# LayerNorm sums in two column tiles of 64, with mean and variance written to both partition halves

**Trace summary.** How to read it: one execution, slowest core, us unless ns; L and a number is a source line. 1 busy time by engine, 2 the same in 40 slices (tenths; PEclk the granted TensorE clock), 3 DMA queues, 4 the chain that set the end, 5 groups by cost and what they waited for, 6 DMA issues and landing times.

```text
span 1021.5 us, 17224 instructions; the slowest of 8 cores (989.5 to 1021.5 us)
## 1 busy us (share of the span) xinstructions
PE 898.6 (88%) x5988; PEld 374.3 (37%) x5988; DVE 501.0 (49%) x635; ACT 624.0 (61%) x489; POOL 405.7 (40%) x385
## 2 busy tenths in 40 slices
PE   4999896978596899987989999989999999999993
PEld 1534342323132333432333333333444444444441
DVE  2177665566884643455483321426524244732125
ACT  0698996968386698996976877677677110021000
POOL 2000016678936599998450160006205204407002
PEclk9999998989798899998989999999999999999997
DMA  9986997988458987785111133311211641224212
GB/s 189 174 225 193 266 183 190 291 250 252 112 161 259 310 219 198 214 235 126 42 42 36 49 126 123 104 42 42 62 52 53 226 124 63 77 68 139 89 42 83
DMA packets 56211, 146.35 MB, mean 143 GB/s; under 512 B 6720, under 2 KB 15040, under 8 KB 54464
## 3 DMA queue, kind: packets, MB, share of 16 engines
q1 hardware_dynamic: 43776, 119.02, 37.9%
q0 software_dynamic: 11776, 25.17, 13.4%
q10 hardware_dynamic: 576, 1.05, 0.3%
HBM read 138.92 MB, written 18.87 MB: 154 GB/s over the span
## 4 chain that ended last, share of the span: by engine, by line
PE 50%; ACT 15%; DVE 13%; DMA 10%; issue 9%; POOL 1%; SPq 1%; DVEq 0%; ACTq 0%; POOLq 0%
PE gps L683 16%; PE gps L669 15%; ACT Pst L833 8%; ACT Tst L815 6%; PE spsP L727 4%; PE gps L637 4%; PE pvO L754 4%; DVE QT L929 3%; DMA qld<-w1P 2%; PE spsP L735 2%; DMA qin<-w1P 2%; DMA wk_bf<-wkP 2%; DMA qin<-w2P 2%; DVE den_sb L859 2%; DMA w1q<-qout 2%
## 5 line engine op out<-in xcount | busy, mean ns | idle before, releaser
L815 ACT ACTIVATE Tst<-spsP 128x1024 f32<-128x1024 f32 x288 | 280.5, 1023 | 104.2 <-PE spsP L727 74.0
L833 ACT ACTIVATE Pst<-Tst,cm 128x3072 bf16<-128x3072 f32 x96 | 274.0, 2854 | 12.6 <-ACT Tst L815 0.9
L669 PE MATMUL gps<-QT,ring 128*128 128x512 bf16 x1024 | 238.9, 389 | 23.1 <-DVE hT L983 11.3
L683 PE MATMUL gps<-hT,ring 128*128 128x512 bf16 x1024 | 228.7, 380 | 6.8 <-DVE hT L983 2.6
L669 PEld LDWEIGHTS gps<-QT,ring 128*128 128x128 fp8e4 x1024 | 97.9, 99 | 155.7 <-issue 50.5
L683 PEld LDWEIGHTS gps<-hT,ring 128*128 128x128 fp8e4 x1024 | 97.0, 98 | 131.6 <-issue 20.0
L727 PE MATMUL spsP<-QT,KT 64*128 64x512 bf16 x576 | 107.8, 393 | 41.9 <-ACT Tst L815 38.0
L983 DVE TENSOR_SCALAR hT<-gps,b_sb 128x512 bf16<-128x512 f32 x77 | 56.9, 748 | 162.7 <-PE gps L669 162.3
L754 PE MATMUL pvO<-Pst,Vv 128*32 128x512 bf16 x1152 | 105.4, 396 | 5.1 <-DVE QT L863 5.1
L798 ACT ACTIVATE hT<-gps,b_sb 128x512 bf16<-128x512 f32 x51 | 34.9, 685 | 120.7 <-PE gps L669 120.7
L481 POOL TENSOR_SCALAR qld<-qld,lim,nlim 128x1024 f32<-128x1024 f32 x64 | 80.5, 1258 | 44.3 <-DMA qld<-w1P 30.6
(11 more groups left out here) (82 smaller groups left out, 728.9 us busy)
## 6 DMA issues: line engine op xcount, KB each, us to landing
qin<-w1P SPq DMA_DIRECT2D x32, 512.0 KB, 6.4
qld<-w1P SPq DMA_DIRECT2D x32, 512.0 KB, 5.5
qin<-w2P SPq DMA_DIRECT2D x32, 512.0 KB, 8.3
ring<-w1q SPq DMA_DIRECT2D x64, 256.0 KB, 2.7
qld<-w2P SPq DMA_DIRECT2D x32, 512.0 KB, 4.8
ring<-w2q SPq DMA_DIRECT2D x64, 256.0 KB, 2.8
ring<-wob SPq DMA_DIRECT2D x32, 256.0 KB, 5.9
xb<-xP POOLq DMA_DIRECT2D x5, 1024.0 KB, 28.1
```

Source lines behind the costliest of these rows:

```text
L669: mm = tensor.matmul(out[:, :], weight(tile, (fc % 2) * 8 + dc), QT_r[:, k, dc, :], start=(dc == 0), stop=(dc == DCH - 1))
L683: mm = tensor.matmul(out[:, :], weight(tile, fc % 16), hT[:, fc * 512:(fc + 1) * 512], start=(fc == 0), stop=(fc == NFC - 1))
L815: scalar.activation(Tst[:, (T % 3) * 1024:(T % 3 + 1) * 1024], spsP[T % 2][:, :], AF.Tanh, scale=1.0 / 240.0).then_inc(sem["tanh"], 1)
L833: scalar.activation(Pst[c % 2][:, :], Tst[:, :], AF.Exp, bias=cm30[:, :], scale=30.0).then_inc(sem["expd"], 1)
```

**Starting point.**

| what | value |
|---|---|
| time, median of 3 runs | 1026.28 us (1024.47 to 1030.57) |
| the profiled execution's own time | 1023.05 us |
| its span, slowest core (2) | 1021.5 us |
| spans of the cores | 989.5 to 1021.5 us |
| TensorE matmul busy | 898.6 us (88%) |
| VectorE / ScalarE / GpSimd busy | 501.0 / 624.0 / 405.7 us |
| chain that ended last | PE 50%, ACT 15%, DVE 13%, DMA 10%, issue 9% |

**Reference program.**

```python
k, v = x @ Wk.T, x @ Wv.T                    # 4 key/value heads of 64, 16 query heads
s = 30 * tanh((q @ k.T) / 8 / 30)            # window of 1024 keys, causal
x = layernorm(x + softmax(s) @ v @ Wo.T)     # (x - mean) / sqrt(var + 1e-5)
Wq1, Wq2 = ternary(W1), ternary(W2)          # clip(round(W / (mean|W| + 1e-5)), -1, 1)
h = relu(x @ Wq1.T + b1)                     # 4096 wide
x = layernorm(x + h @ Wq2.T + b2)
```

**Modification.** Each LayerNorm's two items become one. For each chunk the matmul of x goes to output partitions 0 to 63 and that of the square to partitions 64 to 127 of the same bank, each with 64 columns of ones, at column positions 0 and 64. VectorE then writes the mean twice, to the lower and the upper half, and the variance twice, since each sum is now on half of the partitions. The bank is released after the second variance write. GpSimd's centering waits for a semaphore `mean` of its own. In the plan a LayerNorm takes one place instead of two, so later items move up; a slot with a square root has three items ahead of its last score tile instead of four.

```diff
     fill[28] += held[0:2]
-    fill[29] += held[2:4] + [("st1", 0, 0), ("st1", 0, 1)]
+    fill[29] += held[2:4] + [("st1", 0, 0)]
...
-    first += f2_items(0, 4, 5) + [("st1", 1, 0), ("st1", 1, 1)] + f2_items(0, 5, 8)
+    first += f2_items(0, 4, 5) + [("st1", 1, 0)] + f2_items(0, 5, 8)
     spread(fill, 48, 2.1, first, (58, 62))
     spread(fill, 67, 3.3,
-           f1_items(1)[:6] + [("st2", 0, 0), ("st2", 0, 1)] + f1_items(1)[6:]
+           f1_items(1)[:6] + [("st2", 0, 0)] + f1_items(1)[6:]
            + f2_items(1, 0, 1) + wo_items(2) + f2_items(1, 1, 4)
-           + [("st1", 2, 0), ("st1", 2, 1)] + f2_items(1, 4, 8), (81, 85))
-    late = (f1_items(2)[:6] + [("st2", 1, 0), ("st2", 1, 1)] + f1_items(2)[6:]
+           + [("st1", 2, 0)] + f2_items(1, 4, 8), (81, 85))
...
-        ones_bf = sb("ones_bf", [128, 128], BF16)
+        ones_bf = sb("ones_bf", [128, 64], BF16)
...
             def ln1_center(k):
-                gpsimd.wait_ge(sem["gd"], GROUP[("st1", k, 0)][2])
+                gpsimd.wait_ge(sem["mean"], SQRT_OF[("st1", k)] + 1)
...
-            def stats(kind, k, which):
-                if kind == "st1":
-                    s = sem["cast1" if which == 0 else "sq1"]
-                else:
-                    s = sem["cast2"]
+            def stats(kind, k):
                 sq = sq1 if kind == "st1" else sq2
-                out = bank((kind, k, which))
+                out = bank((kind, k, 0))
                 for dc in range(DCH):
-                    tensor.wait_ge(s, DCH * k + dc + 1)
-                    x = sq2[:, dc * 512:(dc + 1) * 512] if kind == "st1" and k == 0 else QT_r[:, k, dc, :]
-                    rhs = x if which == 0 else sq[:, dc * 512:(dc + 1) * 512]
-                    mm = tensor.matmul(out[:, :], ones_bf[:, :], rhs,
-                                       start=(dc == 0), stop=(dc == DCH - 1))
+                    c = slice(dc * 512, (dc + 1) * 512)
+                    if kind == "st1":
+                        tensor.wait_ge(sem["cast1"], DCH * k + dc + 1)
+                    else:
+                        tensor.wait_ge(sem["cast2"], DCH * k + dc + 1)
+                    x = sq2[:, c] if kind == "st1" and k == 0 else QT_r[:, k, dc, :]
+                    tensor.matmul(out[0:64, :], ones_bf[:, :], x, start=(dc == 0), stop=(dc == DCH - 1),
+                                  tile_position=(0, 0))
+                    if kind == "st1":
+                        tensor.wait_ge(sem["sq1"], DCH * k + dc + 1)
+                    mm = tensor.matmul(out[64:128, :], ones_bf[:, :], sq[:, c],
+                                       start=(dc == 0), stop=(dc == DCH - 1), tile_position=(0, 64))
                 mm.then_inc(sem["g"], 1)
...
-                cut = 4 if c in SQRT_AT else 2
+                cut = 3 if c in SQRT_AT else 2
...
                     mean = mean1 if kind == "st1" else mean2
-                    if j == 0:
-                        if kind == "st2" and k >= 1:
-                            vector.wait_ge(sem["ln2o"], DCH * k)
-                        vector.tensor_single_scalar(mean[:, :], src[:, :], 1.0 / DM, ALU.mult
-                                                    ).then_inc(sem["gd"], 1)
-                        vector.wait_ge(sem["gd"], GROUP[it][2])
-                    else:
-                        m = SQRT_OF[(kind, k)]
-                        if m >= 1:
-                            vector.wait_ge(sem["rs1"], sum(1 for key, o in SQRT_OF.items()
-                                                           if o < m and key[0] == "st1"))
-                            vector.wait_ge(sem["rs2"], sum(1 for key, o in SQRT_OF.items()
-                                                           if o < m and key[0] == "st2"))
-                        chain(vector.tensor_tensor(var_sb[:, :], mean[:, :], mean[:, :], ALU.mult))
-                        vector.scalar_tensor_tensor(var_sb[:, :], src[:, :], 1.0 / DM, var_sb[:, :],
-                                                    ALU.mult, ALU.subtract).then_inc(sem["gd"], 1)
-                        vector.wait_ge(sem["gd"], GROUP[it][2])
-                        vector.tensor_scalar(var_sb[:, :], var_sb[:, :], 0.0, EPS, ALU.max, ALU.add
-                                             ).then_inc(sem["var"], 1)
+                    m = SQRT_OF[(kind, k)]
+                    if kind == "st2" and k >= 1:
+                        vector.wait_ge(sem["ln2o"], DCH * k)
+                    vector.tensor_single_scalar(mean[0:64, :], src[0:64, :], 1.0 / DM, ALU.mult)
+                    vector.tensor_single_scalar(mean[64:128, :], src[0:64, :], 1.0 / DM, ALU.mult
+                                                ).then_inc(sem["mean"], 1)
+                    vector.wait_ge(sem["mean"], m + 1)
+                    if m >= 1:
+                        vector.wait_ge(sem["rs1"], sum(1 for key, o in SQRT_OF.items()
+                                                       if o < m and key[0] == "st1"))
+                        vector.wait_ge(sem["rs2"], sum(1 for key, o in SQRT_OF.items()
+                                                       if o < m and key[0] == "st2"))
+                    chain(vector.tensor_tensor(var_sb[:, :], mean[:, :], mean[:, :], ALU.mult))
+                    vector.scalar_tensor_tensor(var_sb[0:64, :], src[64:128, :], 1.0 / DM, var_sb[0:64, :],
+                                                ALU.mult, ALU.subtract)
+                    vector.scalar_tensor_tensor(var_sb[64:128, :], src[64:128, :], 1.0 / DM,
+                                                var_sb[64:128, :], ALU.mult, ALU.subtract
+                                                ).then_inc(sem["gd"], 1)
+                    vector.wait_ge(sem["gd"], GROUP[it][2])
+                    vector.tensor_scalar(var_sb[:, :], var_sb[:, :], 0.0, EPS, ALU.max, ALU.add
+                                         ).then_inc(sem["var"], 1)
```

More of the change, by code:

```diff
@@ L142, in plan @@
         first += wo_items(1)[3 * dc - 3:3 * dc] + f2_items(0, dc, dc + 1)
-    first += f2_items(0, 4, 5) + [("st1", 1, 0), ("st1", 1, 1)] + f2_items(0, 5, 8)
+    first += f2_items(0, 4, 5) + [("st1", 1, 0)] + f2_items(0, 5, 8)
     spread(fill, 48, 2.1, first, (58, 62))
     spread(fill, 67, 3.3,
-           f1_items(1)[:6] + [("st2", 0, 0), ("st2", 0, 1)] + f1_items(1)[6:]
+           f1_items(1)[:6] + [("st2", 0, 0)] + f1_items(1)[6:]
            + f2_items(1, 0, 1) + wo_items(2) + f2_items(1, 1, 4)
-           + [("st1", 2, 0), ("st1", 2, 1)] + f2_items(1, 4, 8), (81, 85))
-    late = (f1_items(2)[:6] + [("st2", 1, 0), ("st2", 1, 1)] + f1_items(2)[6:]
+           + [("st1", 2, 0)] + f2_items(1, 4, 8), (81, 85))
+    late = (f1_items(2)[:6] + [("st2", 1, 0)] + f1_items(2)[6:]
             + f2_items(2, 0, 1) + wo_items(3) + f2_items(2, 1, 4)
-            + [("st1", 3, 0), ("st1", 3, 1)] + f2_items(2, 4, 8)
-            + f1_items(3)[:6] + [("st2", 2, 0), ("st2", 2, 1)] + f1_items(3)[6:]
-            + f2_items(3, 0, 8) + [("st2", 3, 0), ("st2", 3, 1)])
+            + [("st1", 3, 0)] + f2_items(2, 4, 8)
+            + f1_items(3)[:6] + [("st2", 2, 0)] + f1_items(3)[6:]
+            + f2_items(3, 0, 8) + [("st2", 3, 0)])
     spread(fill, 89, 4, late)
@@ L177, in plan @@
             square_at[c + 1] = [(k, dc) for dc in range(DCH)]
-        c = where[("st1", k, 1)]
+        c = where[("st1", k, 0)]
         if k == 0:
@@ L187, in plan @@
             pack(where[("f1", k, 0)], [("scale1", k, dc) for dc in range(DCH)])
-        c = where[("st2", k, 1)] + (1 if k < 3 else 0)
+        c = where[("st2", k, 0)] + (1 if k < 3 else 0)
         sqrt_at[c] = SQRT_OF[("st2", k)]
@@ L530, in ln2_center @@
             def ln2_center(k):
-                gpsimd.wait_ge(sem["gd"], GROUP[("st2", k, 0)][2])
+                gpsimd.wait_ge(sem["mean"], SQRT_OF[("st2", k)] + 1)
                 xk = x2[k % 2]
@@ L705, in item @@
                 else:
-                    stats(kind, k, j)
+                    stats(kind, k)
             def scores(T):
```

**Predicted.** TensorE was taken as the bound where the change acts on the time. Of 13.8 us saved, the terms left about -4 us, -3.3 after the first LayerNorm took back one: 1023 us, range 1018.5 to 1027.5.

**After the run.** The edit cost 1.4% of the run time.

The changed kernel is slower: ratio to the kernel before 1.0144, 95% interval 1.0094 to 1.0194, some 15 us. It took 1037.81 and 1038.73 us. The mean of the two, divided by the mean of the three times before, is 1.011, which lies inside the interval; the later repetition in the sixth experiment gives 1.018. The prediction was 1023 us, 1018.5 to 1027.5.

What follows compares the result with a forecast made beforehand.

Steps and rivals of the forecast that it cites:

- A pair of 64-column tiles costs what one matmul costs: LayerNorm sums on TensorE: paired tiles run side by side, saving 1.73 us in each of eight LayerNorms, 13.8 us in all.
- Little of the 13.8 us reaches the end: Whole kernel: waits, stalls and tail eat most of the saving, leaving about -4 us, or -3.3 with one taken back.
- all stalls, the first root's wait and the tail: Costs named: stalls of 2.1 + 1.6 + 1.4 us, the first LayerNorm's 1.2 and the tail's 0.4.
- The terms of the sum: Whole kernel: -0.9 - 3.5 - 0.4 + 0.3 + 0.4, about -4 us; the first LayerNorm may take back one: -3.3.
- The first LayerNorms of blocks 2 and 3 keep their saving whole: Four FFN2 items sharing one bank follow these two LayerNorms, so their saving stays whole: 3.5 us.
- The stalls behind the second LayerNorms: Between FFN1 items, the bank is held 3.8 us where the next item covers 1.73; TensorE stalls 1.5 to 2.1 us.
- The tail ends 0.4 us later: Kernel's end: VectorE's 1.15 us idle goes, but two more writes of 0.69 us come, so 0.4 us later.
- The first LayerNorm of block 0 may take back one us: First LayerNorm: the longer VectorE chain holds ScalarE's square root some 1.2 us longer, perhaps taking back one us.
- The strongest way to slower: Tiles with different moving data don't overlap, nothing saved, stalls stay: 1033 us; slower by over 0.5% got chance 0.08.

Runs made afterwards that it cites:

- the sixth experiment: The changed kernel unaltered, run again beside the other runs, against the kernel before: 1034.74 and 1038.97 us, ratio 1.018.

**Why the prediction was wrong.**

It forecast a gain of some 3 us, and the kernel lost 1.44% (1.0094 to 1.0194 as a ratio). **The cause is that the change lengthened and brought forward waits behind the sums by more than the column tiles gave back. Two parts of it are about equal: VectorE's double writes of mean and variance, for which TensorE (for the bank) and ScalarE (for the square root) wait, and three square roots that the plan now starts a slot too early in ScalarE's queue.** With the column tiles alone, mean and variance written once (which leaves out bringing each sum to the other half of the partitions, so the results are wrong), the square roots in their old slots and four items ahead of the last score tile there, the kernel took 0.9921 of the time before. With the double writes put in as well it took 1.0064; with, in their place, the early roots and three items, 1.0061. Each is 1.4%. The unchanged kernel with nothing but the three roots, and what hangs on them, a slot early took 1.0113. The two meet at ScalarE, where one brings the root forward and the other delays its input: with both the kernel took 1.0144 (1.018 when repeated), where 0.9921 and the two losses of 1.4% make 1.021. With only the roots put back in the changed kernel 1.0099 was left (1.0059 to 1.0139), with only single writes 1.0061.

Point by point:

- *A pair of 64-column tiles costs what one matmul costs, 1.73 us saved per LayerNorm, 13.8 us in all.* Right: pairs start 0.22 us apart, and the sums of a LayerNorm fell from 3.5 to 1.7 us.
- *Little of the 13.8 us reaches the end, about 4 us net of the stalls and tail.* This step failed by the price of the double writes, apart from the roots. With the roots and the four items in place, double writes made of a gain of 0.8% a loss of 0.6%: 1.4%, some 14 us, where the prediction had put all stalls, the first root's wait and the tail at 6.7 us together. The gain of the tiles with single writes, some 8 us, was real and lay under larger losses. (The terms of the sum add up to -3.1 us with one taken back, and not to the -3.3 written; the miss does not hang on it.)
- *The first LayerNorms of blocks 2 and 3 keep their saving whole.* This step failed for block 2. It was argued from the bank alone, since the FFN2 items behind share one. ScalarE was left out: the plan hangs the root on the slot of the last sum, and with one item in place of two the root went from slot 85 to 84. Its queue stood 8.5 us for the variance, TensorE idled 5.9 us and then ran 3 us at a granted clock of 0.50. Slots 83 to 88 took 51.1 us in place of 41.9. With the roots put back they took 42.6.
- *The stalls behind the second LayerNorms are 1.5 to 2.1 us.* The mechanism was right and the size too small: 3.50, 2.14 and 2.32 us. In the largest, VectorE had 1.7 us of the attention's division ahead of the mean. The durations were added as if VectorE were free when the sums ended. Single writes, with the roots in place, cut this stall to 2.10 us.
- *The tail ends 0.4 us later.* From the end of the last FFN2 matmul to the variance it takes 8.7 us in place of 6.8 (medians of the cores), so 1.9. The two writes gave their part, net of the idle time saved. The rest is that the square of the mean now takes 1.72 us in place of 0.81, and the last variance step 1.01 in place of 0.50, while GpSimd centers. The mean's second write lets GpSimd start (1004.46 us) just before VectorE squares the mean (1004.54); before, the square came 1.00 us behind GpSimd's start (1005.41 against 1004.41). The Trainium skill, SBUF — State Buffer, section "SBUF: two separate sides", says that a VectorE instruction with two SBUF inputs and a GpSimd instruction that reads SBUF lock the same pair of ports against each other, and that the one that starts first keeps it for its whole length. The trace agrees: where GpSimd does nothing the same square takes 0.69 us. With single writes and the roots in place the square still took 1.72 us, but the last step 0.50, and the stretch was 6.8 us, as before the change: so the 1.9 us go with the double writes.
- *The first LayerNorm of block 0 may take back one us.* It took more: slots 29 to 33 grew from 45.8 to 49.6 us, and with single writes they took 46.4. The term left out the bank: TensorE waited 3.4 to 6.7 us there for the second variance write, and 2.1 to 2.9 with single writes. This was the one place where the prediction looked at ScalarE's wait for the variance, and it did not ask the same of the other roots.
- *Not seen:* three items in place of four ahead of the last score tile in a root's slot. With the roots back and four items again, a wait of 2.39 us in slots 68 to 72 became 0.66 and these slots took 2.4 us less; the ratio fell from 1.0099 to 1.0064, with intervals that overlap.

The strongest way to slower named in the prediction, tiles that do not overlap (1033 us), is refuted by the 0.22 us from pair to pair. Its stalls were real; its price for the tiles was not. The Trainium skill, TensorEngine Tiling (Array Packing), section "PSUM Bottleneck", warns that tiling speeds up TensorE and not the evacuation of PSUM. Here the evacuation not only stayed but grew, by 1.4 us per LayerNorm.

What stays open: how the 1.4% of the double writes divides among the waits, and where a part of the loss lies with the roots alone put back: the sum of the differences between the slots' times (medians of the cores) gives 5.7 of some 10 us. The slots where the kernels with double and with single writes, both with the roots in place and four items, differ most are 29 to 33 (3.5 us), 68 to 72 (2.2), 88 to 94 (2.5) and the stage after 94 (2.8); these add up to 11.0 of the 11.9 us between the two sums. In the last stage the cores of one run spread by up to 1.9 us. No version was tried that brings each sum to all partitions in another way.

**What to carry to other kernels.**

When a change makes items fewer or shorter, print the plan before and after and look for everything whose place hangs on theirs. An in-order engine that reaches a wait too early loses all the work behind it, and moving three such instructions a slot forward cost over 1% here with no work added. Count a saving on TensorE only after adding up the chain that consumes its result: 1.7 us saved per LayerNorm there was outweighed by 1.4 us added on VectorE, because the bank, the square root and the tail all waited for that chain.

**What was not expected of the hardware.**

A 64-partition write takes VectorE as long as a 128-partition one: 0.68 us against 0.69 for the mean, 0.69 against 0.69 for the variance, so two writes of half the partitions cost twice one write of all. TensorE can pay for a stall twice. Around its idle 5.94 us from 687 us on, the granted clock was 1.00 before and 0.50 for the 3 us after, where four-tile products took 0.65 us in place of 0.39. It does not always: after the 3.50 us idle that ended at 546.99 us the clock was 1.00 (547 to 550 us), while after an idle of the same length in the kernel with the roots put back it was 0.64 (559.3 to 564 us). So the price of a stall can be more than its length.
